# Reordering one engine's program in a gated delta recurrence: statistics later, inversion pairs earlier, one weight scaled an iteration later

**Trace summary.** One profiled execution on the slowest core, in us unless ns is written; L12 is line 12 of the kernel. 1 busy time (PEld: TensorE's weight loads), 2 busy tenths in 40 slices (PEclk: granted clock), 3 DMA queues, 4 the chain that ended last, 5 costly groups with the idle time before them and its releaser, 6 DMA issues.

```text
span 2824.1 us, 53001 instructions; the slowest of 8 cores (2808.6 to 2824.1 us)
## 1 busy us (share of the span) xinstructions
PE 2035.4 (72%) x17653; PEld 1419.3 (50%) x17733; DVE 1426.9 (51%) x2646; ACT 1155.4 (41%) x2179; POOL 570.2 (20%) x402
## 2 busy tenths in 40 slices
PE   3357745577365676676677574637999999999999
PEld 2235524355153464455355343414776677667765
DVE  1577855778468778778778778511111111111110
ACT  1246524465254565564465455411332233223322
POOL 1113303123031131132123123102111111112100
PEclk8578867788677887787778786668999999999999
DMA  9523295233942422332333220082211121112100
GB/s 192 171 83 113 95 143 136 105 120 113 135 134 90 152 86 109 128 113 79 124 113 113 76 83 9 20 272 81 77 46 45 60 76 46 46 60 76 46 16 31
DMA packets 60308, 269.13 MB, mean 95 GB/s; under 512 B 10097, under 2 KB 10385, under 8 KB 51602
## 3 DMA queue, kind: packets, MB, share of 16 engines
q1 hardware_dynamic: 52978, 241.60, 24.9%
q0 software_dynamic: 7072, 24.13, 6.9%
HBM read 239.52 MB, written 58.72 MB: 106 GB/s over the span
## 4 chain that ended last, share of the span: by engine, by line
PE 54%; DVE 20%; issue 10%; DMA 5%; ACT 4%; another core or an unknown queue 4%; DVEq 1%; SPq 0%; ACTq 0%; POOL 0%; POOLq 0%
PE PB L1570 16%; PE PB L1584 16%; PE PB L275 7%; DVE tmp L677 4%; PE PB L314 4%; DVE Tl L679 3%; DMA W_bf<-wbf_w 2%; DVE Bt L636 2%; PE PB L300 1%; DVE lam L711 1%; PE PB L434 1%; PE PB L418 1%; PE PB L400 1%; DVE TT L752 1%
## 5 line engine op out<-in xcount | busy, mean ns | idle before, releaser
L1468 ACT ACTIVATE hfm<-PB,b1c 128x256 bf16<-128x256 f32 x512 | 242.8, 475 | 635.2 <-PE PB L1570 634.7
L1570 PE MATMUL PB<-lnTB,W_bf 128*128 128x256 bf16 x4096 | 458.8, 274 | 44.2 <-ACT hfm L1468 43.1
L1570 PEld LDWEIGHTS PB<-lnTB,W_bf 128*128 128x128 bf16 x4096 | 401.3, 98 | 95.6 <-issue 44.7
L1584 PE MATMUL PB<-W_bf,hfm 128*128 128x512 bf16 x2000 | 439.5, 379 | 2.5
L1200 POOL TENSOR_TENSOR Kt<-k,E 128x1024 bf16<-128x1024 bf16 x64 | 135.2, 2112 | 1096.9 <-ACT E L1001 1037.6
L1584 PEld LDWEIGHTS PB<-W_bf,hfm 128*128 128x128 bf16 x2048 | 200.4, 98 | 238.2
L1515 DVE TENSOR_TENSOR xB<-PB,xB 128x512 f32<-128x512 f32 x64 | 44.3, 692 | 504.3 <-PE PB L1584 504.3
L275 PE MATMUL PB<-lnT,WA 128*128 128x256 bf16 x1024 | 168.7, 337 | 78.3 <-ACT W L1116 74.1
L1523 POOL TENSOR_TENSOR xB<-xB,xR 128x1024 f32<-128x1024 f32 x32 | 75.0, 2366 | 703.6 <-DMA xR<-x 703.6
L500 PE MATMUL PB<-WB,y 128*128 128x512 bf16 x496 | 142.4, 457 | 88.5 <-DVE y L809 88.5
L679 DVE TENSOR_TENSOR Tl<-Tl,tmp 128x31 f32<-128x31 f32 (+15 forms) x496 | 170.1, 343 | 54.3 <-DVE tmp L677 3.6
(11 more groups left out here) (153 smaller groups left out, 3538.0 us busy)
## 6 DMA issues: line engine op xcount, KB each, us to landing
WA<-wbf_Wq SPq DMA_DIRECT2D x15, 2048.0 KB, 8.6
WA<-wbf_Wv SPq DMA_DIRECT2D x15, 2048.0 KB, 8.7
WB<-wbf_Wo SPq DMA_DIRECT2D x14, 2048.0 KB, 10.9
WB<-wbf_Wk SPq DMA_DIRECT2D x13, 2048.0 KB, 9.2
xs<-x SPq DMA_DIRECT2D x16, 1024.0 KB, 6.5
x2scratch<-W SPq DMA_DIRECT2D x64, 256.0 KB, 2.5
wbf_w<-w POOLq DMA_DIRECT2D x2, 8192.0 KB, 86.1
xB<-x2scratch SPq DMA_DIRECT2D x16, 1024.0 KB, 4.9
```

The costliest lines, as they stand in the source:

```text
L1468: e.activation(hfm[:, hs * MACRO:(hs + 1) * MACRO], PS[UPB[i % 3]][:, 0:MACRO], AF.Relu, bias=b1c[:, hs:hs + 1]).then_inc(s_h, 1)
L1570: t = e.matmul(PS[UPB[i % 3]][:, 0:MACRO], W1[:, kk * FFN + hs * 128:kk * FFN + (hs + 1) * 128], lnTB[m % 2][:, kk * MACRO:(kk + 1) * MACR ...
L1584: t = e.matmul(PS[DNB[i]][:], hfm[:, hs * MACRO + s * 128:hs * MACRO + (s + 1) * 128], W2[:, hs * D + j * 512:hs * D + (j + 1) * 512], sta ...
```

**Starting point.**

| what | value |
|---|---|
| time, median of 2 runs | 3008.83 us (3002.6 to 3015.06) |
| the profiled execution | 2825.66 us |
| its span, slowest core | 2824.1 us (cores 2808.6 to 2824.1) |
| TensorE matmul busy | 2035.4 us, 72% |
| VectorE busy | 1426.9 us, 51% |
| ScalarE busy | 1155.4 us, 41% |
| GpSimd busy | 570.2 us, 20% |
| chain that ended last: TensorE, VectorE, issue | 54%, 20%, 10% |
| granted TensorE clock, slowest core | 0.831 |

**Computes.**

```python
x = x + attn(layernorm(x)); x = x + ffn(layernorm(x))
# attn, per head of width 128, 8 heads, D = 1024, 2048 tokens
q, k, v = silu(x@Wq), silu(x@Wk), silu(x@Wv)
log_f = log_sigmoid(x @ Wf1 @ Wf2); beta = 2 * sigmoid(x @ Wbeta)
k = l2norm(k)
# two steps for each token: (decay, erase by k), then (erase by k, add k v)
S = exp(g)[:, None] * S + a[:, None] * (b @ S) + k[:, None] * v
o = q @ S                                # after the second step
y = out * sigmoid(x @ Wog1 @ Wog2)
y = rmsnorm_per_head(y) * norm_w
return y @ Wo
# ffn: relu(x@w1 + b1) @ w2 + b2, width 4096
```

**Change tried.** On VectorE, three inversion pairs stand between the first R and the first state update, fourteen more ahead of the row-norm copy (`dve_hl`) and the layernorm of chunk it+3, and the remaining groups are smaller. TensorE makes the four q k products (`Aq`) ahead of the four transposes of K (`Kt`). Wo is scaled in iteration -1, behind 17 pairs, and no longer in iteration -2; its pieces are staged in S0f and gate, and the results in Bt[1], R and W, in place of Ktm and TT. TT is cleared on GpSimd at the start.

```diff
 def pe_Kt(e, n):
     for hp in range(4):
-        b, f = next_bank(RING_C, "Kt", n, hp)
...
         b, f = next_bank(RING_C, "Aq", n, hp)
         e.wait_ge(bank_read[b], f - 1)
...
+    for hp in range(4):
+        b, f = next_bank(RING_C, "Kt", n, hp)
+        e.wait_ge(bank_read[b], f - 1)
+        for i in range(8):
+            u = 8 * hp + i
+            t = e.transpose(psb(b)[:, i * 128:(i + 1) * 128], Kt[:, u * 128:(u + 1) * 128], IDB)
         t.then_inc(bank_full[b], 1)
...
 def dve_mul(e, n, hp):
+    if n == 1 and hp == 0:
+        e.wait_ge(d_wos, 48)
...
 def dve_wo(e):
-            t = e.tensor_scalar((Ktm if kk < 4 else TT)[:, (kk % 4) * D:(kk % 4 + 1) * D],
-                                (S0f if kp % 2 == 0 else Mx)[:, k2 * D:(k2 + 1) * D],
+            dst = Bt[1][:, kk * D:(kk + 1) * D] if kk < 4 else (R, W)[kk // 2 - 2][:, k2 * D:(k2 + 1) * D]
+            t = e.tensor_scalar(dst, (S0f if kp % 2 == 0 else gate)[:, k2 * D:(k2 + 1) * D],
                                 nw[:, kk:kk + 1], 0.5, ALU.mult, ALU.mult)
...
     e.memset(S0b[:], 0.0).then_inc(v_set, 1)
-    e.wait_ge(d_wos, 32)
-    e.memset(TT[:], 0.0).then_inc(v_set, 1)
...
 def dve_a(e):
...
                     if vm:
-                        for c in range(2):
-                            dve_R(e, m, c)
-                            dve_SO(e, m, c)
+                        dve_R(e, m, 0)
+                    if vn:
+                        elim(e, n, 0, 3)
+                    if vm:
+                        dve_SO(e, m, 0)
+                        dve_R(e, m, 1)
+                        dve_SO(e, m, 1)
                     if vn:
                         for hp in range(4):
                             dve_Aq(e, n, hp)
                     if vd:
                         dve_ss(e, d)
                     if vn:
-                        elim(e, n, 0, 10)
+                        elim(e, n, 3, 17)
+                    if it == -1:
+                        dve_wo(e)
                     if vm:
                         dve_hl(e, m)
                     if vl:
                         dve_norm(e, it + 3)
                     if vn:
-                        elim(e, n, 10, 14)
+                        elim(e, n, 17, 19)
                     if vl:
                         dve_lt(e, it + 3)
                     for half in range(2):
                         if vm:
                             dve_bc(e, m, 2 * half)
                             dve_bc(e, m, 2 * half + 1)
-                        if vn:
-                            elim(e, n, 14 + 4 * half, 18 + 4 * half)
+                        if vn and half == 0:
+                            elim(e, n, 19, 22)
...
-                    if it == -2:
-                        dve_wo(e)
...
 def pool_mul(e, n, hp):
-        b, f = USE["Aq", n - 1, hp]
+        b, f = USE["Kt", n - 1, hp]
...
 def pool_a(e):
     e.memset(Vh[:], 0.0).then_inc(g_set, 4)
+    e.memset(TT[:], 0.0).then_inc(g_set, 1)
...
+def sp_wo(e, kp):
+    if kp >= 2:
+        e.wait_ge(v_wo, kp - 1)
+    e.dma_start((S0f if kp % 2 == 0 else gate)[:].rearrange("p (k j) -> p k j", k=2),
+                wh["Wo"].ap()[kp * 256:(kp + 1) * 256, :].rearrange("(k p) j -> p k j", p=128)
+                ).then_inc(d_stage[kp % 2], 16)
...
 def sync_a(e):
+    for kp in range(2):
+        sp_wo(e, kp)
     for it in range(-1, NMA):
...
         if vn:
             sp_vh(e, n)
+        if it == -1:
+            for kp in range(2, 4):
+                sp_wo(e, kp)
+            e.wait_ge(v_wo, 4)
+            e.dma_start(wbf["Wo"].ap()[:, 0:4 * D], Bt[1][:]).then_inc(d_wos, 16)
+            e.dma_start(wbf["Wo"].ap()[:, 4 * D:6 * D], R[:]).then_inc(d_wos, 16)
+            e.dma_start(wbf["Wo"].ap()[:, 6 * D:8 * D], W[:]).then_inc(d_wos, 16)
```

More of the change, by code:

```diff
@@ L239, in pe_Kt @@
                                      qd[n % 2][:, u * 64:(u + 1) * 64], start=True, stop=True)
+                    t.then_inc(bank_full[b], 1)
+                for hp in range(4):
[4 more added lines that the diff above has]
+                        t = e.transpose(psb(b)[:, i * 128:(i + 1) * 128], Kt[:, u * 128:(u + 1) * 128], IDB)
                     t.then_inc(bank_full[b], 1)
@@ L694, in dve_lanes_out @@
                 else:
-                    e.wait_ge(v_set, 4)
+                    e.wait_ge(g_set, 6)
                 for b in (1, 3):
@@ L911, in act_Kt @@
                     e.wait_ge(bank_full[sb_], sn)
-                elif hp == 0:
-                    e.wait_ge(d_wos, 32)
                 e.copy(Ktm[:, hp * 1024:(hp + 1) * 1024], psb(b)).then_inc(bank_read[b], 1)
@@ L1051, in act_merge @@
                 else:
+                    if nm == "Z1" and hp == 0 and m == 0:
+                        e.wait_ge(d_wos, 48)
                     if nm == "Z1" and hp == 0 and m:
@@ L1317, in sync_a @@
                 e.dma_start(wbf["Wv"].ap(), WA[:]).then_inc(d_wvs, 16)
[L1318 to L1333, removed]
+                b, n = USE["v", 0, 3]
+                e.wait_ge(bank_full[b], n)
+                e.wait_ge(d_wvs, 16)
+                e.dma_start(WA[:], wbf["Wq"].ap()).then_inc(d_wa, 16)
+                sp_x(e, 2)
+                for kp in range(2):
+                    sp_wo(e, kp)
                 for it in range(-1, NMA):
```

**Forecast.** The prediction took VectorE as the engine almost everything waits on. About 7 us in each of 14 to 15 iterations, near 100 us, and about 9 us at the start made a gain near 107 us: 2903 us, range 2860 to 2960.

**Outcome.** The kernel now needs 3.9% less time.

| what | before | after |
|---|---|---|
| profiled execution | 2825.66 us | 2719.64 us |
| undisturbed executions | 2825.6 to 2860.0 us | 2714.2 to 2722.1 us |
| ratio, with 95% interval | 1 | 0.9611 (0.9598 to 0.9625) |
| TensorE matmul busy | 2035.4 us, 72% | 2032.5 us, 75% |
| VectorE busy | 1426.9 us, 51% | 1432.6 us, 53% |

The change is faster by 3.9%. The median of all 13 executions after is 2722.11 us, outside the predicted range of 2860 to 2960 us. The two executions that gave the base of 3008.83 us have no clocks on record, but in later executions at 3003 to 3050 us the cores that took that long had a granted clock of 0.73 to 0.77, beside 0.82 to 0.84 on the other die, and the comparisons leave such executions out, as does the word "undisturbed" of an execution.

A forecast was written before the change was run, and what follows sets the result against it.

The forecast's parts named there:

- a gain near 107 us: Whole kernel: near 100 us from the iterations and about 9 us from the start, summed to near 107 us.
- VectorE is what almost everything waits for: Inner iteration: almost everything waits on VectorE, which idles only where released late, by 1.50, 2.01 and 5.03 us.
- seven pairs fit: Ahead of the row-norm copy: 8.5 us of gaps take seven pairs of near 1.0 us; the copy keeps its time.
- the new order of the products makes part of the room: VectorE's q k products: made back to back, they lose most of a 2.01 us wait, leaving 2.0 us for pairs.
- 7 us in each of 14 to 15 iterations, near 100 us: Row-norm copy to first transpose: 30.4 us falls to some 23.3 in each iteration that runs all stages.
- The start, 9 us forecast: Wo's scaling: some 22 of 25.4 us go, near 13 us come back one iteration later, leaving about 9 us.
- The other side: Row-norm copy onward: pairs outlast the gap, TensorE's clock drops, Wo loads delay first iterations; about 3015 us, no separate chance.

**Why the prediction was right in its sum and wrong in its time.**

**The main cause of the measured outcome** is that 17 instead of 10 inversion pairs stand ahead of the row-norm copy on VectorE. This copy waits for row statistics that TensorE and ScalarE bring at their own time: it starts 70 to 71 us behind the transpose that ends the inversion before it, in every kernel measured. Seven pairs moved into that wait and into smaller gaps, and the stretch behind the copy, up to the next such transpose, fell from 30.6 to 23.3 us in each iteration. With this order of the pairs alone in the kernel before, the time fell by 3.3% (ratio 0.9666), and with VectorE's old order put back in the changed kernel it was only 1.0% below the kernel before (0.9904).

**The time, wrong.** The prediction set 2903 us, which is a gain near 107 us taken from the timed 3008.83 us (that difference is 2902). The step that failed is the choice of the number from which the gain is taken. The profiled execution of the same kernel already stood at 2825.66 us, 34 us below the whole predicted range, and all eight further executions of it lay between 2825.6 and 2962.4 us. From the profiled execution the same sum gives 2719 us, and the changed kernel's profiled execution took 2719.64, which is 106.0 us less than 2825.66. The ratio is 0.9611, where 2903 to 3008.83 is 0.965. That the gain was met within 1 us is in part luck, since its terms missed to both sides: the iterations gave 93.1 us where near 100 were forecast, and the start and the end 14.2 where 9 were.

**That VectorE is what almost everything waits for, and that seven pairs fit, right.** The prediction found 8.5 us of gaps (1.50 at the state update, 2.01 at a product, 5.03 at the copy) for seven pairs of near 1.0 us, and forecast 23.3 us behind the copy. Measured are 23.3 us in the mean, and the copy kept its time behind the transpose within 0.2 us.

**That the new order of the products makes part of the room, mostly wrong.** The prediction let the four q k products come back to back so that their 2.0 us of waits make room for pairs. With TensorE's order put back, the pairs still fitted and the copy still waited (2.12 us in one iteration, 0.9 in the mean). The order's worth is 0.5 us an iteration (94.3 against 93.8 us), by way of earlier statistics. The three pairs ahead of the first state update are worth 0.6 us: without them VectorE reaches the copy late. Each of the two is small beside the 7.2 us of the longer group ahead of the copy, and near what one profiled execution of each kernel can tell.

**7 us in each of 14 to 15 iterations, near 100 us, mis-sized.** The eleven ordinary iterations gave 7.4 us each, 81.1 together, a little more than forecast. The last two gave 9.1 together, and the two in which FFN weights are converted to bf16 through HBM only 1.7 and 1.2: in sum 93.1 us. In those two a conversion of 87.7 us is under way, VectorE waits 46.55 us for a load of x that lands with it, 73.1 us after its issue, and ScalarE waits 58.93 us for a store that lands with it too. With the conversions moved to the end of the first part these iterations fell from 141.5 and 139.7 us to 93.5 and 93.4, so the conversions make them long. Which of the two waits holds them stays open, since both went at once. The move brought the whole kernel nothing (ratio 0.9639): ScalarE then waited 113 us for stores of the last iteration beside the conversions. The prediction had counted the two iterations as ordinary ones, although the kernel before showed 74.2 us of waits for x in two places.

The Trainium skill, in "DMA: Bandwidth & Descriptors", section "Queues, rings and completion order", says that an engine takes turns between the queue rows that have work, one packet at a time. By that rule a large transfer slows the loads of another queue and doesn't stop them; the trace agrees so far that a 2048 KB weight load landed in 56.3 us inside the conversion and in 9.0 us in the median of all. How the turns are divided no run here shows.

**The start, 9 us forecast, 13.3 measured.** With Wo's later scaling alone, the first inversion ended 8.6 us sooner, which is the forecast. With the new order of the products added it ended another 1.7 us sooner, and with that of the pairs another 3.0. The prediction had counted neither there.

**The other side, feared and not met.** The prediction feared that the pairs outlast the gap, push out all that follows and leave TensorE waiting at a lower clock. In the run without the early three pairs they did outlast it, by 0.8 us, and the price was 0.6 us an iteration. So an overfull gap cost here about its excess. The granted clock rose, from 0.831 to 0.854 on the slowest core; the gain isn't its work, since at nearly one clock (0.840 to 0.846 and 0.845 to 0.849) the stretch behind the copy was 30.4 us with the old order of the pairs and 23.3 with the new.

**What to carry to other kernels.**

Where an engine with a fixed program waits for a result that others bring at their own time, put independent work of just that length ahead of the wait; read the length from the idle time, and check that the releasing chain doesn't pass through the moved work. Cut the iteration at the waited-for instruction and measure both halves: it tells at once which half a change has moved. Before a saving per iteration is multiplied, look for iterations that are set by something else. Before a bulk transfer is moved, look for every load and store that will then run beside it. Where the timed and the profiled execution of one kernel differ by more than the gain in question, work the new time out from both.

**What the runs showed of the hardware.**

A conversion that writes 8192 KB of bf16 weights from HBM to HBM, issued by GpSimd, took 87.7 us, and what SyncE's queue moved at the same time was slow: a 1024 KB load of x took 73.1 us instead of 6.8 in the median, a 2048 KB weight load 56.3 instead of 9.0, and two 256 KB stores 60.1 in the median instead of 2.3. Without a conversion beside them the same iterations had no such waits. Issued together in the last iteration, two conversions took 82.3 and 157.4 us from issue to landing, and four 256 KB stores beside them 42 to 89 us.
